# Six transformer layers: earlier start from zeros alone, and a last step with its shift transfer in two pieces and its gate and residual on VectorE

## The diff under test

At the start of the layers GpSimd writes `zero` first, with a semaphore of its own. VectorE clears XS after that alone, ScalarE waits for the cleared XS, and TensorE waits only for loads made long before. VectorE waits for the other memsets where it first needs one. In the last step the transfer of 127 rows is issued as rows 0 to 111 and rows 112 to 126, and the last step's gate and residual are computed by VectorE right after its last addition; the earlier steps of the last layer keep theirs on GpSimd.

```diff
@@ -1066,6 +1066,8 @@
     s_wf = m.count("l_wf", 16 * 9)
     s_wr = m.count("l_wr", 16)
     s_one = m.count("l_one")
+    s_zero = m.count("l_zero")
+    s_xz = m.count("l_xz")
     s_vz = m.count("l_vz", 16)
     xT = m.count("l_xT")
     hal = m.count("l_hal")
@@ -1119,8 +1121,9 @@
     fxd = m.count("l_fx")
     xm = m.count("l_xm", 16)
     fin = m.count("l_fin", 2)
+    fin_last = m.count("l_finl", 2)
     out = m.count("l_out", 16)
-    READY = 9
+    READY = 6
 
     def tile(n):
 
@@ -1185,7 +1188,9 @@
             sp.wait_ge(xc.sem, xc.at(u))
             if u > 0:
                 sp.wait_ge(fn.sem, fn.at(u - 1))
-            sp.dma_start(fs[1:P, 1, :, :], XC[0:P - 1, u % 2, :, :]).then_inc(fsh.sem, 16)
+            parts = ((0, 112), (112, P - 1)) if u == STEPS - 1 else ((0, P - 1),)
+            for lo, hi in parts:
+                sp.dma_start(fs[lo + 1:hi + 1, 1, :, :], XC[lo:hi, u % 2, :, :]).then_inc(fsh.sem, 16)
             row = XC[P - 1:P, (u - 1) % 2, :, :] if u % NT else zrow[:, :, :]
             sp.dma_start(fs[0:1, 1, :, :], row).then_inc(fsh.sem, 16)
 
@@ -1222,19 +1227,22 @@
                 sp.wait_ge(vp.sem, vp.at(B * last * NT - 1))
                 sp.dma_start(XM, w["x_mid"]).then_inc(xm.sem, 16)
             if d == 2 and is_step(u - 3) and u - 3 >= last * NT:
-                sp.wait_ge(fin.sem, fin.at(u - 3 - last * NT))
+                if u - 3 == STEPS - 1:
+                    sp.wait_ge(fin_last.sem, 2)
+                else:
+                    sp.wait_ge(fin.sem, fin.at(u - 3 - last * NT))
                 sp.dma_start(w["out_dram"][:, :, (u - 3) % NT, :], X[:, :, (u - 3) % NT, :]).then_inc(out.sem, 16)
         sp.wait_ge(out.sem, out.at(NT - 1))
 
     def on_pool(pool):
+        pool.memset(zero[:, :], 0.0).then_inc(s_zero.sem, 1)
         pool.memset(power[:, :], -0.5).then_inc(s_one.sem, 1)
         pool.memset(kH[:, :, :, :], 0.0).then_inc(s_one.sem, 1)
         pool.memset(zrow[:, :, :], 0.0).then_inc(s_one.sem, 1)
         lo = LASTW // 32 * 32
-        pool.memset(zero[:, :], 0.0).then_inc(s_one.sem, 1)
         pool.memset(W1[:, 2 * FF:FPAD], 0.0).then_inc(s_one.sem, 1)
         pool.memset(three[:, :], 1.5).then_inc(s_one.sem, 1)
-        pool.wait_ge(s_one.sem, 6)
+        pool.wait_ge(s_one.sem, 5)
         pool.memset(HH[lo:lo + 32, NCH - 1, :], 1.0).then_inc(s_one.sem, 1)
         pool.wait_ge(s_one.sem, READY)
 
@@ -1335,7 +1343,7 @@
                 frs_power(u - 2)
             if is_tile(s - 1):
                 norms(s - 1)
-            if d == 2 and is_step(u - 3) and u - 3 >= last * NT:
+            if d == 2 and is_step(u - 3) and last * NT <= u - 3 < STEPS - 1:
                 result(u - 3)
 
 
@@ -1344,11 +1352,10 @@
     BLOCK, FIRST_Q = 256, (105, 105, 98, 98)
 
     def on_pe(pe):
-        pe.wait_ge(s_one.sem, READY)
         pe.wait_ge(s_c.sem, s_c.at(0))
         pe.wait_ge(s_w0s.sem, s_w0s.at(2))
 
-        none = (s_one.sem, READY)
+        none = (s_c.sem, s_c.at(0))
         fa, fb, fc_, fd = [none, none], [none, none], [none, none], [none, none]
 
         def free(*banks):
@@ -1542,7 +1549,7 @@
 
     def on_act(act):
         act.preload_act_table_set(LOG_EXP)
-        act.wait_ge(s_one.sem, READY)
+        act.wait_ge(s_xz.sem, 2)
 
         def input_T(n):
             u, b, t, l = tile(n)
@@ -1776,7 +1783,7 @@
 
         def ff_stats(u):
             dve.wait_ge(fk.sem, fk.at(u))
-            dve.wait_ge(fsh.sem, fsh.at(u))
+            dve.wait_ge(fsh.sem, fsh.at(u) + (16 if u == STEPS - 1 else 0))
             for b in range(B):
                 i = dve.bn_stats(fst[:, b, :], fs[:, :, b, :])
             i.then_inc(fsd.sem, 1)
@@ -1799,6 +1806,8 @@
 
         def ff_value(u, i):
             lo, c = CH[i]
+            if u == 0 and i == 0:
+                dve.wait_ge(s_one.sem, READY)
             if i == 0:
                 dve.wait_ge(s_wf.sem, s_wf.at(u // NT))
                 dve.wait_ge(gd.sem, gd.at(u))
@@ -1815,11 +1824,18 @@
             dve.tensor_tensor(out=xt, in0=xt, in1=PC[:, 0, :].rearrange("p (b n) -> p b n", b=B),
                               op=ALU.add).then_inc(fxd.sem, 1)
 
-        dve.wait_ge(s_one.sem, 7)
+        def last_result(u):
+            xt = X[:, :, u % NT, :]
+            dve.wait_ge(fxd.sem, fxd.at(u))
+            dve.tensor_tensor(out=xt, in0=xt, in1=gate_b[:, :, :], op=ALU.mult).then_inc(fin_last.sem, 1)
+            dve.wait_ge(fin_last.sem, 1)
+            dve.wait_ge(xm.sem, 16)
+            dve.tensor_tensor(out=xt, in0=xt, in1=XM[:, :, u % NT, :], op=ALU.add).then_inc(fin_last.sem, 1)
+
+        dve.wait_ge(s_zero.sem, 1)
         for j in range(2):
             dve.tensor_scalar_mul(XS[:, :, j, :], zero[:, :].unsqueeze(2).broadcast_to([P, B, P + 2]), 1.0)\
-                .then_inc(s_one.sem, 1)
-        dve.wait_ge(s_one.sem, READY)
+                .then_inc(s_xz.sem, 1)
         input_T(0)
         for s in range(LAST_SLOT):
             u, d = divmod(s, B)
@@ -1846,6 +1862,8 @@
                 input_T(s + 1)
             if d == 3 and is_step(u - 2):
                 ff_down(u - 2)
+                if u - 2 == STEPS - 1:
+                    last_result(u - 2)
             if d == 3 and is_step(u - 1):
                 ff_scale(u - 1)
             if d == 2 and is_step(u - 2):
```

## The program it belongs to

```python
for i in range(6):
    x = attn_layer(shift_tokens(x), Wqkv[i], q_scale[i], k_scale[i], Wo[i]) + x   # 16 heads of 64, window 32
    x = ffn_layer(shift_tokens(x), ln_g[i], ln_b[i], W1[i], b1[i], W2[i], b2[i]) + x
...
x = x + gb * layers(h)

def shift_tokens(t):
    a, s = jnp.split(t, 2, -1)                       # two halves of the 128 columns
    s = jnp.pad(s, ((0, 0), (1, 0), (0, 0)))[:, :-1] # second half comes from the row before
    return jnp.concatenate([a, s], -1)
```

## Baseline

| what | us |
|---|---|
| time, median of 3 runs (3673.99 to 3676.83) | 3676.13 |
| profiled execution, its own time | 3676.79 |
| its span | 3675.0 |
| first memset of the layers starts | 750.60 |
| ScalarE's first copy into XS starts | 754.07 |
| TensorE's first projection starts | 755.40 |
| last shift transfer is issued | 3642.82 |
| statistics of the last step start | 3650.80 |
| GpSimd's two passes of the last step (L1307, L1311), 1.26 each | 3669.79 to 3672.39 |

### Its profile

One profiled execution on the slowest core, in us unless ns is written; L12 is line 12 of the kernel. 1 busy time (PEld: TensorE's weight loads), 2 busy tenths in 40 slices (PEclk: granted clock), 3 DMA queues, 4 the chain that ended last, 5 costly groups with the idle time before them and its releaser, 6 DMA issues.

```text
span 3675.0 us, 161687 instructions
## 1 busy us (share of the span) xinstructions
PE 3518.1 (96%) x70540; PEld 2666.8 (73%) x70540; DVE 3185.6 (87%) x4422; ACT 2870.5 (78%) x5288; POOL 2576.6 (70%) x2106
## 2 busy tenths in 40 slices
PE   6999999869999999999999999999999999999996
PEld 2222222358888888888888888888888888888885
DVE  7999999578888988888888889888888888888884
ACT  3999999857777787877777787878777777777774
POOL 3222111278888888888888888888888888888883
PEclk8999999989999999999999999999999999999999
DMA  4110000034444444444444444444444444444432
GB/s 121 40 42 22 23 20 19 16 96 111 122 115 110 126 116 117 117 113 114 128 115 120 113 115 127 113 118 114 114 122 120 117 118 111 132 119 111 115 111 73
DMA packets 210250, 366.48 MB, mean 100 GB/s; under 512 B 37106, under 2 KB 81734, under 8 KB 209222
## 3 DMA queue, kind: packets, MB, share of 16 engines
q1 hardware_dynamic: 209482, 355.05, 35.1%
HBM read 236.73 MB, written 111.67 MB: 95 GB/s over the span
## 4 chain that ended last, share of the span: by engine, by line
PE 46%; DVE 14%; ACT 9%; issue 5%; POOL 5%; ACTq 0%; POOLq 0%; DVEq 0%
PE PB L1447 8%; PE PA L1371 8%; PE PD L1399 6%; PE PD L1460 5%; PE PB L1371 4%; PE PC L1421 4%; PE PC L1499 3%; DVE T L1756 3%; PE PA L1430 3%; PE PC L1475 2%; POOL T L1283 2%; DVE T L1746 2%; DVE T L1750 2%; DVE ss L1762 2%; ACT Vs L1565 1%
## 5 line engine op out<-in xcount | busy, mean ns | idle before, releaser
L1265 POOL TENSOR_TENSOR T<-T 128x1024 f32<-128x1024 f32 x384 | 907.3, 2379 | 8.7 <-DVE T L1756 8.7
L1283 POOL TENSOR_TENSOR T<-T,rn 128x1024 f32<-128x1024 f32 x384 | 731.4, 1905 | 27.7 <-POOL rn L1276 1.3
L1371 PE MATMUL PA<-Wqkv,XS 128*128 128x512 f32 x2304 | 633.0, 410 | 9.8 <-DVE XS L1710 9.1
L759 DVE TENSOR_REDUCE negmax<-p_max 128x1 f32<-128x1024 f32 x512 | 588.9, 1214 | 15.5 <-PE p_max L659 13.4
L821 ACT ACTIVATE E<-p_low 128x512 f32<-128x512 f32 x1024 | 554.0, 596 | 27.7 <-PE p_low L683 16.9
L1371 PEld LDWEIGHTS PA<-Wqkv,XS 128*128 128x128 f32 x2304 | 417.0, 194 | 80.7 <-DVE XS L1710 10.7
L1728 DVE TENSOR_REDUCE sm<-Ew 128x16 f32<-128x1024 f32 x192 | 233.6, 1217 | 236.7 <-ACT Ew L1589 236.7
L1762 DVE TENSOR_REDUCE ss<-SQ 128x32 f32<-128x2048 f32 x192 | 436.9, 2276 | 0.0
L1399 PE MATMUL PD<-ident,T 128*128 128x128 f32 x3072 | 410.7, 277 | 17.5 <-POOL T L1283 16.2
L1447 PEld LDWEIGHTS PB<-ET,VW 64*64 64x64 f32 x24576 | 376.4, 135 | 45.6 <-DVE T L1756 29.6
L1447 PE MATMUL PB<-ET,VW 64*64 64x32 f32 x24576 | 398.2, 220 | 10.6 <-DVE T L1756 5.2
(11 more groups left out here) (167 smaller groups left out, 6988.7 us busy)
## 6 DMA issues: line engine op xcount, KB each, us to landing
VW<-v_rows SPq DMA_DIRECT2D x768, 256.0 KB, 4.6
v_rows<-Vs SPq DMA_DIRECT2D x192, 512.0 KB, 3.4
Wraw<-in_Wqkv SPq DMA_DIRECT2D x40, 192.0 KB, 5.0
QA<-parts_q SPq DMA_DIRECT2D x384, 16.0 KB
KA<-parts_k SPq DMA_DIRECT2D x192, 32.0 KB
fs<-XC SPq DMA_DIRECT2D x48, 127.0 KB
parts_q<-AO SPq DMA_DIRECT2D x8, 384.0 KB, 2.6
parts_k<-AO SPq DMA_DIRECT2D x8, 384.0 KB, 3.3
```

What stands on the lines that cost most here:

```text
L759: dve.tensor_reduce(negmax[:, qh, c, qt:qt + 1], p_max[:, k % 2, :], axis=AX.X, op=ALU.max, negate=True).then_inc(s_mr.sem, 1)
L1265: pool.tensor_tensor(out=t_, in0=t_, in1=T2[:, i * HALF:(i + 1) * HALF], op=ALU.add).then_inc(ad.sem, 1)
L1283: pool.tensor_tensor(out=t_, in0=t_, in1=rn[:, p, i * LH:(i + 1) * LH].unsqueeze(2).broadcast_to([P, LH, LD]), op=ALU.mult).then_inc(no.se ...
L1371: mm = pe.matmul(pair[:, half, :], XS[:, b, i, 1:P + 1], Wqkv[:, l % 2, j, lo:lo + 512], start=(k == 0), stop=(k == 2))
```

## Measured

Change in run time: -0.2%.

The changed kernel takes 3669.19 us (median of 22 runs, 3665.29 to 3671.73), the kernel before 3676.78 us (22 runs, 3672.38 to 3680.51). The ratio is 0.998 with a 95% interval of 0.9975 to 0.9986, so the change saves 7.6 us, between 5.1 and 9.2 (3676.78 x 0.0014 and x 0.0025). The profiled executions stand 5.7 us apart: spans of 3675.0 and 3669.3 us (times 3676.79 and 3671.08).

What follows compares the result with a forecast made beforehand. TensorE is busy over most of the span, but the change acts outside it, on chains of single operations at start and end. 3676.13 - (1.9 + 4.3 + 1.15 = 7.35) = 3668.8 us, range 3664.5 to 3672.8.

Steps and rivals of the forecast that it cites:

- shift term: Last step's shift transfer: cut into 112 and 15 rows, it lets the statistics start 4.3 us earlier, everything behind following.
- The start: Start of the layers: ScalarE's first copy into XS comes 1.7 to 2.1 us earlier, 1.9 in the sum.
- The step that missed: Start of the layers: ScalarE's table load ends last, at 751.88; XS is clear by 751.6, or 752.3 if slowed.
- The layers keep their length, so the start's gain moves everything behind it: Layers between start and end: their length stays, and the pipeline behind ScalarE's copy moves as a whole, 1.7 to 2.1 us.
- The forecast's way to the other side: Unrolled streams: changed waits cost 192 tiles about 0.09 us each, 17 us, giving 3686 us; slower by over 0.2%: 0.06.
- Gate and residual on VectorE: End of the last step: two passes of 0.69 us on VectorE for 1.26 us each on GpSimd, saving 1.15 us.
- The sum: Whole kernel: 1.9 + 4.3 + 1.15 = 7.35 us saved, 3676.13 - 7.35 = 3668.8 us.

## Afterwards

### Why the prediction was right in direction and size, and which terms missed

The main cause of the saving is the shift transfer of the last step. In one piece of 127 rows it kept the statistics waiting 7.98 us from its issue, moving at 17 to 25 GB/s with 0.07 to 0.08 of the DMA engines busy; cut into 112 and 15 rows it kept them 4.36 us. With that cut alone the kernel took 3671.79 us against 3675.61, 3.8 us less, which the times alone just fail to resolve; with the cut moved by one row, to 113 and 14, in the otherwise whole change, the wait was 7.56 us and the time 3673.13 us, 2.5 below the kernel before in place of 7.6. Everything behind the statistics in the last step is one chain, so the wait comes off the end: from their start to the end of the span are 24.20 us before (3650.80 to 3675.0) and 23.96 in the changed kernel (3645.34 to 3669.3), the difference being 1.23 us gained at the gate and 0.99 lost to TensorE's clock, both below.

The Trainium skill, "DMA: Bandwidth & Descriptors", section "Why a DMA increments its semaphore by 16 and not by 1", states that a transfer is split over the largest k up to 16 that divides the slowest dimension of both sides, and names 127 partitions as a case of k = 1. The traces agree: 0.07 of sixteen engines busy with 127 and with 113 rows, up to 0.54 while the 112 rows move.

Point by point:

- **Size of the shift term: direction right, 0.7 us too large.** The forecast counted two issues of 0.65 us ahead of the one-row piece and 2.3 us for its landing, a saving of 4.3 us. The issues put that piece 1.53 us behind the first, not 1.3, and from its issue to the statistics 2.83 us went by, not 2.3 (3642.51 to 3645.34). The saving was 3.62 us in the full change; other profiles with the 112-row cut had waits of 4.65 and 4.96 us. With the bytes spread, issue and landing of the one-row piece set the wait: the data were nearly all moved by 3643.5, the statistics began at 3645.34, and in the kernel with the cut alone a last lone 1 KB moved after a pause, behind 3644.0.
- **The start: 1.60 us at ScalarE's copy and 1.66 at the first projection, forecast 1.9 (1.7 to 2.1).** The step that missed held that ScalarE's table load would end last. VectorE's clearing of XS ended last, at 752.55 us against 752.00 for the load: it took 1.70 us in place of 0.77, because GpSimd cleared kH beside it. The forecast had allowed for a slowed clearing, until 752.3, but put the middle of its range into the sum. With GpSimd held until XS was clear the clearing took 0.77 us and the first projection came 0.6 us sooner after the first memset (2.56 against 3.14 us). The Trainium skill, "Advanced Engine Details and Errata", section "VectorE Performance Modes", says that VectorE's second SBUF port is shared with GpSimd, and that GpSimd's instructions and VectorE's instructions in a two-port mode interfere with or block each other. The 1.70 against 0.77 us fit that; whether the clearing ran in a two-port mode no run here shows.
- **"The layers keep their length, so the start's gain moves everything behind it": borne out as far as the last step.** From the layers' first memset to ScalarE's last copy of the attention result, four profiles with the old start had 2886.59, 2885.91, 2886.28 and 2887.47 us (mean 2886.56), four with the new one 2884.90, 2885.90, 2884.59 and 2884.59 (mean 2885.00): 1.6 us gained, about what the first projection gained (1.7 us, and 2.2 in the kernel with GpSimd held). The two groups don't overlap, but 2885.91 and 2885.90 all but touch. Behind that copy TensorE's clock hides part of it. From the copy to the last shift issue a kernel took 4.0 us where the clock stayed at 1.00, and 5.3 to 5.6 us where it stood at 0.50 for part of the way, in one of the four profiles with the old start and in three of the four with the new one. So up to the last shift issue the means differ by only 0.9 us (2890.99 against 2890.06). The change need not be the reason: the kernel before took 5.63 us there in one profile and 4.04 in the other. By times the start alone isn't resolved: 3672.38 us, 3.2 us less, with an interval from 1.1 us slower to 5.5 us faster.
- **The forecast's way to the other side, 0.09 us lost in each of the 192 tiles, 17 us in all: not seen.** No run shows such a term. The layers took 1.6 us less up to the last step, as said, and not 17 more.
- **Gate and residual on VectorE: right.** Two passes of 0.69 us for two of 1.26 and a shorter handover took the end from 5.98 to 4.75 us behind the start of the last addition, 1.23 us against 1.15 forecast. Alone it moved the time by 0.6 us, which the runs don't resolve.
- **The sum.** Forecast 7.35 us and 3668.8; measured 7.6 us (5.1 to 9.2) and 3669.19. The pieces seen in the traces add to 1.66 + 3.62 + 1.23 = 6.5 us, which lies in the interval. That the median came within 0.4 us is partly luck: two terms were 0.2 and 0.7 us too large, and what TensorE's clock gives or takes in the last step, 1.0 us and more, was in no term.
- **A term that was not in the forecast: 1.0 us of TensorE clock, its cause open.** In the last step TensorE pauses and restarts at 1.2 GHz (granted clock 0.50). In both profiles of the kernel before it was back at 2.4 GHz 3.1 to 3.3 us after the first product behind the layer norm began, in the changed kernel it took 5.7, and the stretch from that product to the last addition is 10.3 against 11.26 us. The view by stretches of the kernel before, whose first product starts at 3658.75 (the third column from the end is the granted clock):

```profile
3660.20:3661.60 1.40, 1.40 (x5) 1.11 (x4) 0.00 (x0) 0.69 (x1) 1.03 (x1) 0.50 0.00 0
3661.60:3662.60 1.00, 1.00 (x6) 0.76 (x5) 0.00 (x0) 0.73 (x2) 0.00 (x0) 0.86 0.36 111
```

The same view of the kernel with only the gate and residual moved to VectorE, first product at 3658.78:

```profile
3660.20:3661.60 1.40, 1.40 (x5) 1.11 (x4) 0.00 (x0) 0.69 (x1) 1.07 (x1) 0.50 0.00 0
3661.60:3662.60 1.00, 1.00 (x4) 0.81 (x3) 0.00 (x0) 0.69 (x1) 0.00 (x0) 0.50 0.35 101
3662.60:3664.00 1.40, 1.40 (x4) 1.06 (x4) 0.00 (x0) 0.98 (x2) 0.00 (x0) 0.50 0.41 115
```

In both the pause was the same (TensorE idle 7.97 and 7.99 us ahead of the layer norm's transposes), both ran the same products in the same time at first, and yet the clock rose 2 us later in the second. It had also fallen at another moment, 8.4 us ahead of that first product in place of 7.1. So the shorter pause that the cut transfer brings isn't needed for the late rise. The kernel before by itself shows that the moments of the clock move from one execution to the next: of its two profiles one had the clock at 0.50 shortly before the last shift issue and the other at 1.00, with 5.63 and 4.04 us for the same work. Two profiles of the kernel before, both with the early rise, against six of changed ones, all late, still leave open whether the late rise is chance alone. The Trainium skill, "TensorE: Matmul & The Clock Gate", section "Part 1: The HAM clock gate (the "warmup" mystery)", says that the monitor behind the clock is free-running and doesn't reset when a kernel starts. By that the moment of the rise would be chance; the two kernels with equal work agree with it, and the eight profiles of this stretch neither bear it out nor refute it. The six carry 0.9 to 1.0 us that the two of before don't, and the profiled pair shows 5.7 us saved where the medians show 7.6.

### What to carry to other kernels

When a transfer is on the critical path, read the busy share of the DMA engines while it runs: 0.07 of sixteen engines means that one engine carries it. A cut into a large piece whose row count is a multiple of 16, here 112, and a small rest was worth its extra issue; one row off, and nearly all of the gain was gone. At a stage's start, order an engine's first writes by who waits for them, and look at what runs beside the one that is waited for. Parts worth 1 to 4 us of 3676 are better sized from timelines, by distances between events, than from times, since the runs of one kernel spread over 4 to 8 us. But read the granted clock beside each distance, and take a second profile of the same kernel: here the clock alone moved two distances by 1.0 and 1.6 us.

### What the runs showed of the hardware

- A transfer of 127 rows of 1 KB from SBUF to SBUF moved at 17 to 25 GB/s with 0.07 to 0.08 of the engines busy, one of 113 rows at 24 GB/s with 0.07; with 112 and 15 rows it was up to 147 GB/s and 0.54.
- Issued behind the two pieces, the one-row piece of 1 KB took, from its issue to its reader's start, 2.83 us in the changed kernel and 3.45 us (3641.89 to 3645.34) in the kernel with the cut alone.
- VectorE's two clearings of 128x520 took 0.77 us with GpSimd idle and 1.70 beside its memset. GpSimd suffered as well: its memset of zrow went from 0.30 to 0.59 us.
- After equal pauses and with equal work, TensorE's clock returned from 1.2 to 2.4 GHz 3.1 us or 5.2 us after the first product; the later return lengthened the stretch by 0.9 us.
- In two profiles of the same kernel, the kernel before, the clock stood at 0.50 for part of the way from ScalarE's last copy of the attention result to the last shift issue, or not at all; the same work took 5.63 or 4.04 us.
